# Attention and mixture-of-experts block: ScalarE's square roots between the exponentials and the sigmoid's table

**Profile.** How to read it: one execution, slowest core, us unless ns; L and a number is a source line. 1 busy time by engine, 2 the same in 40 slices (tenths; PEclk the granted TensorE clock), 3 DMA queues, 4 the chain that set the end, 5 groups by cost and what they waited for, 6 DMA issues and landing times.

```text
span 341.4 us, 9294 instructions
## 1 busy us (share of the span) xinstructions
PE 328.0 (96%) x3067; PEld 307.5 (90%) x3067; DVE 276.2 (81%) x1136; ACT 205.8 (60%) x450; POOL 239.7 (70%) x243
## 2 busy tenths in 40 slices
PE   6999888999999999999999999999999999999995
PEld 6898687899999999999999999999998999999992
DVE  3699896997878778887979798988878888856585
ACT  3679843656566585657575947474768565674320
POOL 5677634567788788788788787887777788777500
PEclk9899999999999999999999999999999999999999
DMA  7998544599788878887888888888788878873698
GB/s 229 359 383 288 136 93 134 187 299 297 195 207 188 223 174 225 168 233 178 217 202 212 190 198 190 214 183 211 183 202 204 187 212 181 212 144 32 130 379 255
DMA packets 60111, 71.16 MB, mean 208 GB/s; under 512 B 14880, under 2 KB 47904, under 8 KB 60064
## 3 DMA queue, kind: packets, MB, share of 16 engines
q1 hardware_dynamic: 42592, 56.40, 52.4%
q0 software_dynamic: 15360, 13.12, 26.0%
q10 hardware_dynamic: 2112, 1.05, 1.0%
HBM read 54.72 MB, written 15.43 MB: 205 GB/s over the span
## 4 chain that ended last, share of the span: by engine, by line
PE 77%; ACT 9%; DVE 5%; DMA 4%; issue 3%; POOL 2%; POOLq 0%; ACTq 0%; DVEq 0%
PE bank L1368 27%; PE bank L1378 11%; PE bank L1293 11%; PE bank L1302 5%; PE bank L1413 3%; PE bank L1387 3%; DMA gath<-xng,idx_g 3%; PE bank L1419 2%; PE bank L1437 2%; ACT L541 2%; PE bank L1453 2%; PE bank L1334 2%; PE bank L1238 2%; ACT L544 2%; ACT L654 1%
## 5 line engine op out<-in xcount | busy, mean ns | idle before, releaser
L507 POOL DMA_INDIRECT acc<-ys,idx_g x64 | 102.8, 1607 | 26.7 <-issue 13.1
L1368 PE MATMUL bank<-xe,ew 128*128 128x160 f32 x768 | 116.7, 302 | 0.7 <-ACT xe L605 0.4
L1368 PEld LDWEIGHTS bank<-xe,ew 128*128 128x128 f32 x768 | 107.4, 190 | 2.5 <-ACT xe L605 1.4
L488 POOL DMA_INDIRECT gath<-xng,idx_g x80 | 80.2, 1003 | 33.8 <-issue 24.7
L569 ACT ACTIVATE si<-bank 128x480 f32<-128x480 f32 (+1 forms) x96 | 52.1, 542 | 59.2 <-PE bank L1368 29.8
L783 DVE TENSOR_TENSOR ac<-si,bank 128x480 f32<-128x480 f32 x64 | 41.7, 651 | 18.1 <-ACT si L569 15.3
L1378 PE MATMUL bank<-ew,ac 128*128 128x128 f32 x384 | 53.4, 275 | 0.0
L1378 PEld LDWEIGHTS bank<-ew,ac 128*128 128x128 f32 x384 | 49.5, 192 | 1.0 <-issue 0.2
L1293 PE MATMUL bank<-xT,shw 128*128 128x128 f32 x384 | 49.4, 280 | 0.2 <-DVE acs L774 0.2
L1293 PEld LDWEIGHTS bank<-xT,shw 128*128 128x128 f32 x384 | 47.2, 198 | 0.3 <-issue 0.2
L611 ACT ACTIVATE ys<-bank,gath 128x128 f32<-128x128 f32 x64 | 23.5, 368 | 13.3 <-PE bank L1378 13.3
(11 more groups left out here) (170 smaller groups left out, 577.7 us busy)
## 6 DMA issues: line engine op xcount, KB each, us to landing
ew<-in_expert_w SPq DMA_DIRECT2D x64, 384.0 KB, 4.0
ew<-in_expert_w SPq DMA_DIRECT2D x64, 192.0 KB, 3.5
ew<-acc SPq DMA_DIRECT2D x8, 512.0 KB, 6.0
x_sb<-in_x SPq DMA_DIRECT2D x8, 256.0 KB, 6.3
xng<-xn SPq DMA_DIRECT2D x8, 256.0 KB, 4.9
acc<-zeros SPq DMA_DIRECT2D x4, 512.0 KB, 4.6
acc<-betas SPq DMA_DIRECT2D x4, 512.0 KB, 2.8
gath<-xng,idx_g POOLq DMA_INDIRECT x80, 4.1
```

Source lines behind the costliest of these rows:

```text
L488: pool.indirect_dma_start(out=gath[:, p, m, :], out_offset=None, in_=xng, in_offset=bass.IndirectOffsetOnAxis(ap=idx_g[:, g % 4, m:m + 1], ...
L507: pool.indirect_dma_start(out=acc[adds_to[g, m]], out_offset=bass.IndirectOffsetOnAxis(ap=idx, axis=0), in_=src, in_offset=None, compute_o ...
L1368: last = pe.matmul(h_view(n, half_ + 1, CAP)[:, c, :], ew[p][m][:, k * P:(k + 1) * P], xe[:, p, m, :], start=True, stop=True)
```

**Starting point.**

| | before |
|---|---|
| time, median of 3 runs | 343.4 us (342.23 to 343.65) |
| profiled execution, its own time | 343.27 us |
| its span | 341.4 us |
| TensorE (PE) busy | 328.0 us, 96% |
| VectorE (DVE) busy | 276.2 us, 81% |
| ScalarE (ACT) busy | 205.8 us, 60% |
| GpSimd (POOL) busy | 239.7 us, 70% |
| table loads of ScalarE, L541 / L544 / L654 | 21 / 16 / 4, 1283 ns each |
| mean granted clock of TensorE | 0.995 |

**Task.**

```python
xn = layernorm(x)                          # over the 128 features
# linear attention, 16 heads of depth 8
q, k, v = heads((xn @ W + b) @ W2 + b2)    # three times, other weights
q, k = elu(q) + 1, elu(k) + 1              # needs exponentials
S = k^T q   (per head, 8 x 8)
o = (v @ S) / (sum(q * k) + 1e-6)
y = xn + o @ Wo + bo
attn = gamma * (y - mean(y)) * rsqrt(var(y) + 1e-3) + beta
# 64 experts, top 8 of a softmax over the gates, and one shared expert; F = 384
ffn = shared(xn) + sum over the 8 of w_e * (x1 * silu(x2)) @ w2_e.T
out = x + attn + ffn
```

**Change tried.** After groups 3, 7 and 11 no roots are taken. The same roots are taken one group later (4, 8 and 12), between the exponentials and the load of SiLU's table that stands there in every group. The fourth set, after group 14, stays.

```diff
@@ ScalarE, for g in range(NG) @@
                 if attend:
                     exp_of(g + 1)
+                    if g in (4, 8, 12):
+
+                        attention_std(g // QUAD - 1)
                     load_silu()
                 pair_copy(g)
                 silu(('e', g, 1))
...
                     y_copy(g, 2)
                     first_copy(g + 1)
-                if g in (3, 7, 11, 14):
+                if g == NG - 2:
 
                     attention_std(g // QUAD)
                     load_silu()
```

**Effect.** New time over old: 1.0078, so slower.

| | before | changed |
|---|---|---|
| time, median of 25 runs each | 342.87 us (341.23 to 344.97) | 345.52 us (344.06 to 349.13) |
| ratio | | 1.0078, 95% interval 1.0059 to 1.0097 |
| span of the profiled execution | 341.4 us | 343.6 us |
| ScalarE busy | 205.8 us | 202.1 us |
| table loads L541 / L544 / L654 | 21 / 16 / 4 | 18 / 16 / 4 |

The change made the kernel slower by 2.65 us (345.52 - 342.87), though ScalarE does less.

A forecast was written before the change was run, and what follows sets the result against it. TensorE, busy 96% of the span, was taken as the bound. Up products 1.17 us late instead of 0.35 lose 0.82 us net in groups 4, 8 and 12, 2.5 us in all: 345.9 us, range 345.0 to 346.7.

The forecast's parts named there:

- What the old place cost: Ends of groups before 4, 8 and 12: roots and table loads cost TensorE 0.35 us a time, about 1.0 us in three.
- twice 1.52 us: End of group 3: ScalarE's time for the roots and the table load behind them, mostly made up by mid group 4.
- What the new place costs: Groups 4, 8, 12, between exponentials and pair copy: 1.52 us inserted, up products 1.17 us late instead of 0.35.
- The 4.5 us less work: ScalarE over the whole kernel: three table loads fewer, 4.5 us less work, not on the path.
- That nothing makes up for it: Behind expert 2's up products: TensorE is full, so the net loss of 0.82 us a group stays, 2.5 us in three.
- The other side: Groups 4, 8, 12: exponentials start early enough that the inserted 1.52 us fits, three 0.35 us are won, time 342.4 us.
- the one point where ScalarE touches TensorE's path: Expert 2's up products need the pair copy, behind the exponentials and sigmoid's table load; copy forecast to end 8.11 us in.
- 1.0 us given back at the groups' ends: Taking roots and their second table load out of the ends returns 0.35 us each, about 1.0 us in three.

**Why the prediction was right.**

The prediction was 345.9 us (345.0 to 346.7), slower by 2.5 us. Measured were 345.52 us against 342.87, 2.65 us or a ratio of 1.0078 (1.0059 to 1.0097).

**The main cause.** The change removes three table loads of ScalarE, but puts the load of the square roots' table behind the exponentials, where ScalarE has only about 0.5 us of slack ahead of TensorE, which is busy 96% of the span. In each of groups 4, 8 and 12 TensorE waits 0.91 us idle for ScalarE's pair copy ahead of the up products of expert 2, and the group takes 17.49 us instead of 16.66 (16.31 in a group without roots). Three times 0.83 us is 2.5 us. Taking the table load alone away, by copies in place of the roots in the very same place, brought the group to 16.31 us and the whole kernel to a ratio of 0.9992 (0.9969 to 1.0014).

**What the old place cost: right in the trace.** The prediction put the roots and two table loads at a group's end at only 0.35 us for TensorE, since ScalarE's later idle time takes up the rest. With copies in their place, and no table loads, the following group's period fell from 16.66 to 16.31 us. In an undisturbed group ScalarE idles 1.39 us ahead of the first SiLU and 0.74 us ahead of the exponentials, and its pair copy ends 0.5 us before TensorE starts on it. The prediction counted the two loads and the root as twice 1.52 us; the trace has 1.52 us for the first load and the root and 1.40 us for the second load (123.15 to the SiLU at 124.55), 2.92 us in all. Less these 2.6 us that is 0.3 us, near the 0.35. The forecast used the 0.35 and not the 3.04, so the time was not touched by it.

**What the new place costs: right.** Forecast were a pair copy that ends 8.11 us into the group, up products that end at 10.06, and a loss of 1.17 us against an undisturbed group. Measured: 8.12 us, 10.07 us and 1.18 us. The sum works because nothing on ScalarE behind the exponentials waits: table and root, 1.52 us, move all that follows, and about 0.5 us of slack takes up part. With a root's table load added at that place in the eleven other groups from 1 to 14, each took 1.16 us more than undisturbed and the kernel 357.09 us, 4.3% over the kernel before. The 4.5 us less work that the prediction counted for ScalarE were 3.7 us of busy time (205.8 to 202.1), and off the path as it said.

**That nothing makes up for it: right.** The fourteen periods from group 0's exponentials to group 14's came out 2.54 us longer in the profile. The rest of the difference between the two profiled spans (1.28 us earlier before the groups, 0.94 us more after them) belongs to single executions: the tail of the changed kernel's profile ended in a read-back of the scattered rows that took 10.59 us, and the changed kernel with only the pair copy put ahead of the roots in groups 4, 8 and 12 had a tail of 50.97 us, shorter than the 51.15 of the kernel before, and reached group 0's exponentials at 59.00 us.

**The other side: it did not happen.** The way to a faster kernel was that the exponentials start so much earlier that the 1.52 us fits. They did start 0.71 us earlier, 4.09 us into the group (124.84 - 120.75) where it was 4.80 before (126.78 - 121.98), and that is why the old 0.35 us comes back. But 4.09 us is where they start in an undisturbed group, and earlier they can't, because they wait for VectorE's bias addition, which waits for TensorE. Only what stands ahead of that wait can use it: with the three sets of roots ahead of the load of the exponentials' table instead of behind the exponentials, the same number of loads, the kernel took 342.08 us against 342.06 for the kernel before, and the group 16.64 us.

**What was too narrow.** The prediction named the pair copy as the one point where ScalarE touches TensorE's path there. It is the wait that holds TensorE in the changed kernel, but the first of two that the roots delay. With the pair copy put ahead of the roots, TensorE started the up products in time and then waited 1.06 us in the middle of them for the SiLU of expert 1, which stands behind the same table loads; the kernel took 345.03 us against 342.06. The sum was not touched, since in the changed kernel the wait for the pair copy (until 8.17 us into the group) covers the one for the SiLU, which ended 8.58 us in, during the first half of the up products.

**Where the runs are less clear.** The forecast counts 1.0 us given back at the groups' ends. It is there in each of groups 4, 8 and 12, but both kernels with copies in place of the roots, at the groups' ends and in the middle, should have been 1.0 us faster than the kernel before (ratio 0.997) and measured 1.0009 (0.9993 to 1.0026) and 0.9992 (0.9969 to 1.0014). In their profiles other groups took 0.80 and 0.76 us more, and in the three longest of these the chain goes through gathers from memory (rows for the next group's experts) that landed late. All of the 0.76 us and 0.45 of the 0.80 us stood in groups 1 and 2, ahead of the first place where these kernels differ from the kernel before, so the copies did not cause them. The other 0.35 us, in group 8, may come from TensorE running into the gathers because it is earlier. That would explain only part of the missing 1.0 us in the medians; the rest stays open.

**The price of one load: as in the trace before.** Root and its table load together took 1.52 us at both places. The Trainium skill, "ScalarE: Activation LUTs", section "What ACT_TABLE_LOAD costs", gives about 1283 ns for a load and about 1380 ns more for a drain, 2.66 us for every switch. The trace agrees with the 1283 ns (1.28 us a load here) and not with the drain: the load starts 0.02 us after the exponentials end, and the root runs 0.01 us after the load. By that figure of the Trainium skill each new load would have cost its group some 2.6 us (1.18 + 1.38, an estimate) where 1.18 was measured; the measurement decides. The Trainium skill, "ScalarE: Activation LUTs", section "Rules for kernel authors", advises to group work by table set and finish one before switching. The change goes that way, 41 loads to 38, and was slower: the count of loads alone did not decide here.

**What to carry to other kernels.**

Price a removed or moved instruction on a half-idle engine by the idle time that follows it before the next hand-over to the bounding engine: here two loads and a root of 2.9 us cost 0.35 us at one place, and one load and a root of 1.52 us cost 1.18 us about 5 us further on. In an engine's fixed list a wait on another engine absorbs what stands ahead of it and not what stands behind it, so when work has to be put into a list, put it ahead of the wait. Freeing one consumer of a delayed engine helps only if the next one in its list isn't due at almost the same time.

**What the runs showed that was not expected.**

- With the pair copy first, the group grew to 17.69 us, more than the 17.49 it was meant to cure: the copy came so early that it waited 0.40 us for TensorE's transposes, and ScalarE, which runs its list in order, began the table loads that much later.
- ScalarE's copies needed no table load of their own (the weighted copy at 123.76, behind the exponentials' table, ahead of the exponentials), where they otherwise run in the stretches of the SiLU's table.
- Late gathers stand in the chain of some executions, and the end of the kernel is set now by TensorE's last products, now by a read-back of the scattered rows. The gathers moved single periods by 0.3 to 0.8 us and the tail differed by 0.9 us between the two profiles, up to about a third of what this change does.
